# Cross-attention of a decoder layer: the add into x and the split of the maxima on GpSimd, and 13 maximum units ahead of the exponentials instead of 17

**Profiler page.** How to read it: one execution, slowest core, us unless ns; L and a number is a source line. 1 busy time by engine, 2 the same in 40 slices (tenths; PEclk the granted TensorE clock), 3 DMA queues, 4 the chain that set the end, 5 groups by cost and what they waited for, 6 DMA issues and landing times.

```text
span 978.3 us, 16123 instructions
## 1 busy us (share of the span) xinstructions
PE 914.2 (93%) x5278; PEld 522.4 (53%) x5279; DVE 555.0 (57%) x1007; ACT 387.5 (40%) x1053; POOL 188.1 (19%) x225
## 2 busy tenths in 40 slices
PE   5999999999999983899999999789999999999997
PEld 3677667667766752123223232355556666666654
DVE  6766776676677677877777877354212222222225
ACT  3543343344334344167777777531112222222210
POOL 3645322112112213000000000005711111111110
PEclk9999999999999987589999999979999999999999
DMA  6921220000000003313333330451221111111107
GB/s 204 221 64 44 61 68 5 16 5 16 14 13 16 7 1 106 88 56 109 108 95 92 89 104 1 152 168 64 97 53 47 43 43 43 43 43 43 43 26 269
DMA packets 71443, 67.97 MB, mean 69 GB/s; under 512 B 15986, under 2 KB 62482, under 8 KB 71410
## 3 DMA queue, kind: packets, MB, share of 16 engines
q1 hardware_dynamic: 68002, 58.20, 21.1%
q0 software_dynamic: 3408, 9.34, 2.7%
HBM read 44.48 MB, written 22.88 MB: 69 GB/s over the span
## 4 chain that ended last, share of the span: by engine, by line
PE 81%; DVE 6%; POOL 3%; issue 3%; ACT 3%; DMA 2%; SPq 1%; ACTq 0%; POOLq 0%; DVEq 0%
PE ps L1401 14%; PE ps L1415 7%; PE ps L1228 7%; PE ps L1235 7%; PE ps L1092 6%; PE ps L1076 6%; PE ps L1083 5%; PE ps L1210 5%; PE ps L1146 5%; PE ps L1134 4%; POOL xsort L584 3%; PE ps L1114 3%; PE ps L1123 3%; PE ps L1339 2%; PE ps L1407 2%
## 5 line engine op out<-in xcount | busy, mean ns | idle before, releaser
L858 DVE TENSOR_REDUCE xnm<-ps 128x2 f32<-128x1024 f32 x128 | 151.0, 1218 | 40.5 <-PE ps L1210 39.7
L620 ACT ACTIVATE region_a<-ps,nmax 128x128 f32<-128x128 f32 x256 | 90.7, 367 | 188.6 <-DVE nmax L787 188.6
L694 ACT ACTIVATE region_b<-ps 128x512 f32<-128x512 f32 x256 | 145.0, 594 | 49.2 <-PE ps L1228 45.2
L1401 PE MATMUL ps<-region_a,xn 128*128 x312 | 143.9, 604 | 0.1
L529 POOL TENSOR_TENSOR region_a<-region_a,rinv 128x512 f32<-128x512 f32 x64 | 66.7, 1041 | 239.6 <-DVE rinv L793 239.6
L1228 PE MATMUL ps<-region_b 98*128 98x512 bf16 x256 | 93.4, 395 | 13.1 <-ACT region_b L694 11.4
L1009 DVE TENSOR_TENSOR region_b<-region_b,ps 128x512 f32<-128x512 f32 x39 | 26.8, 687 | 137.8 <-ACT region_b L743 137.8
L1210 PE MATMUL ps<-region_b 96*128 96x512 bf16 x256 | 84.9, 418 | 7.7 <-DMA region_b<-scr_q 5.1
L1401 PEld LDWEIGHTS ps<-region_a,xn 128*128 128x128 f32 x312 | 56.1, 189 | 61.1 <-issue 58.0
L590 POOL DMA_INDIRECT ydst<-xn,dest x39 | 37.9, 972 | 207.4 <-ACT xn L749 207.4
L743 ACT ACTIVATE region_b<-ps 128x512 f32<-128x512 f32 x39 | 23.3, 597 | 135.9 <-PE ps L1401 135.9
(11 more groups left out here) (137 smaller groups left out, 1184.4 us busy)
## 6 DMA issues: line engine op xcount, KB each, us to landing
region_a<-in_L_ffn_w_dram SPq DMA_DIRECT2D x16, 512.0 KB, 3.3
region_b<-scr_k SPq DMA_DIRECT2D x96, 64.0 KB, 2.5
xsort<-zrow SPq DMA_DIRECT2D x1, 4992.0 KB, 22.4
xn<-xsort SPq DMA_DIRECT2D x39, 128.0 KB, 2.1
region_b<-in_L_ffn_w_dram SPq DMA_DIRECT2D x8, 512.0 KB, 8.0
region_a<-ydst SPq DMA_DIRECT2D x8, 512.0 KB, 7.3
region_a<-in_L_attn_w_qkv_dram SPq DMA_DIRECT2D x16, 192.0 KB, 2.8
scr_k<-region_b SPq DMA_DIRECT2D x24, 128.0 KB
```

The lines of the kernel that those rows point to most:

```text
L620: nc.scalar.activation(pr[:, b % 2, h, t, :], ps[:, SCORES + h, t * P:(t + 1) * P], ACT.Exp, bias=nmax[:, b % 2, j:j + 1], accum_out=rsum[ ...
L694: nc.scalar.activation(ex[:, k % 2, h, :], ps[:, 4 + u % 2, :], ACT.Exp).then_inc(ex_ready, 1)
L858: nc.vector.tensor_reduce(xnm[:, par, h, 2 * q2:2 * q2 + 2], ps[:, 2 * (u % 2):2 * (u % 2) + 2, :], AXX, ALU.max, negate=True).then_inc(nm ...
L1401: mm = nc.tensor.matmul(ps[:, bank, :], xgT[:, par, c, :], we[:, c, :], start=(c == 0), stop=(c == DC - 1))
```

**Timings so far.**

| | before |
|---|---|
| median of 3 runs | 981.89 us |
| the profiled execution's own time | 980.05 us |
| its span | 978.3 us |
| TensorE (PE) busy | 914.2 us, 93% |
| VectorE (DVE) busy | 555.0 us, 57% |
| ScalarE (ACT) busy | 387.5 us, 40% |
| GpSimd (POOL) busy | 188.1 us, 19% |
| in 424 to 598 us (repeated groups): PE, DVE, ACT, POOL busy | 166.82, 138.41, 130.00, 4.30 of 174 us |
| TensorE's granted clock in 384 to 396, 396 to 410, 410 to 424, 424 to 598 us | 0.50, 0.50, 0.61, 1.00 |
| the same in 598 to 612, 612 to 626, 626 to 645 us | 1.00, 0.88, 0.76 |

**Computes.**

```
x = x + window_attention(layernorm(x))            # 4 x 512 x 256, 16 heads
q = layernorm(x); k = v = ctx                      # cross-attention, 16 heads of 16
scores = einsum('bqnd,bknd->bnqk', q, k) / sqrt(16)
x = x + einsum('bnqk,bknd->bqnd', softmax(scores), v)
x = x + experts(layernorm(x))                      # router, 8 experts, top 2, a shared expert
```

**Change tried.**

`AHEAD` goes from 17 to 13. VectorE's `cross_split_max`, and the add at the end of its `cross_add`, go to GpSimd, which runs them in a loop over the groups with the copies of the values among them; `xo` gets two buffers. `turn_max` comes a step later in a group. In the last group but one the rows of the layer norm (`ln_rows`) come after the group's maxima on VectorE instead of ahead of them.

```diff
-AHEAD = 17
+AHEAD = 13
@@ GpSimd
+            def cross_split_max(n, par):
+                pool.wait_ge(nmax_ready, 8 * n + 8)
+                nc.gpsimd.tensor_tensor(xm2[:, par, 0, :, :], xnm[:, par, :, :], ones[:, 0:HG * QT].rearrange("p (h t) -> p h t", h=HG),
+                                        ALU.mult).then_inc(part1_ready, 1)
+                pool.wait_ge(part1_ready, n + 1)
+                nc.gpsimd.tensor_tensor(xm2[:, par, 1, :, :], xnm[:, par, :, :], xm2[:, par, 0, :, :],
+                                        ALU.subtract).then_inc(m2_ready, 1)
+            def cross_add(n, b, g):
+                pool.wait_ge(xo_ready, n + 1)
+                part_x = xs[:, bass.ds(b * QT, QT), g * HG * XD:(g + 1) * HG * XD]
+                nc.gpsimd.tensor_tensor(part_x, part_x, xo[:, g % 2, :, :, :].rearrange("p t h d -> p t (h d)"),
+                                        ALU.add).then_inc(x2_ready, 1)
+            first = (AHEAD + 1) // 8
+            for m in range(first):
+                cross_split_max(m, m % 2)
+            with pool.Fori(0, B - 1) as b:
+                for g in range(NG):
+                    n = b * NG + g
+                    cross_split_max(n + first, (g + first) % 2)
+                    if g == NG - 1:
+                        pool.wait_ge(pv_done, QT * (n + 1))
+                        values(b + 1)
+                    cross_add(n, b, g)
...
@@ VectorE
-                if u == 7:
-                    cross_split_max(n, par)
...
-                dve.wait_ge(xo_ready, n + 1)
-                part_x = xs[:, bass.ds(b * QT, QT), g * HG * XD:(g + 1) * HG * XD]
-                nc.vector.tensor_tensor(part_x, part_x, xo[:, :, :, :].rearrange("p t h d -> p t (h d)"),
-                                        ALU.add).then_inc(x2_ready, 1)
...
-            def cross_group(n, b, g, units=8):
+            def cross_group(n, b, g, units=8, beside=None):
                 for i in range(units):
                     w = AHEAD + 1 + i
                     cross_max(n + w // 8, (g + w // 8) % 2, w % 8)
+                if beside:
+                    beside()
                 cross_add(n, b, g)
...
-                if g == NG - 2:
-                    ln_rows(dve, 2, 0, NT - QT, 2 * B + 1)
-                cross_group((B - 1) * NG + g, B - 1, g, units_left(g))
+                cross_group((B - 1) * NG + g, B - 1, g, units_left(g),
+                            (lambda: ln_rows(dve, 2, 0, NT - QT, 2 * B + 1)) if g == NG - 2 else None)
                 if g == NG - 3:
                     dve.wait_ge(x2_ready, (B - 1) * NG)
                     ln_stats(dve, 2, 0, NT - QT, 2 * B + 1)
@@ TensorE, cross_group
-                        if i == 3 and more:
+                        if i == 4 and more:
                             turn_max(n + 1, (g + 1) % 2, left=0 if units == 8 else n)
```

More of the change, by code:

```diff
@@ L132, in decoder_layer @@
         xr = sb("xr", [P, QT, HG])
-        xo = sb("xo", [P, QT, HG, XD])
+        xo = sb("xo", [P, 2, QT, HG, XD])
         view = planner(region_a)
@@ L556, in _ @@
                                         ALU.subtract).then_inc(parts_ready, 1)
-            with pool.Fori(1, B) as b:
-                pool.wait_ge(pv_done, NG * QT * b)
-                values(b)
+            def cross_split_max(n, par):
[11 more added lines that the diff above has]
+            first = (AHEAD + 1) // 8
+            pool.wait_ge(route_consts_ready, 6)
+            for m in range(first):
[8 more added lines that the diff above has]
+                    cross_add(n, b, g)
+            for g in range(NG):
+                n = (B - 1) * NG + g
+                if n + first < B * NG:
+                    cross_split_max(n + first, (n + first) % 2)
+                cross_add(n, B - 1, g)
             def write_dest(i, t0, t1):
@@ L874, in cross_add @@
                 dve.wait_ge(xr_ready, n + 1)
-                nc.vector.tensor_tensor(xo[:, :, :, :], sums[:, :, :, 0:XD],
+                if g:
+                    dve.wait_ge(x2_ready, n)
+                nc.vector.tensor_tensor(xo[:, g % 2, :, :, :], sums[:, :, :, 0:XD],
                                         xr[:, :, :].unsqueeze(3).to_broadcast([P, QT, HG, XD]), ALU.mult).then_inc(xo_ready, 1)
-                dve.wait_ge(xo_ready, n + 1)
-                part_x = xs[:, bass.ds(b * QT, QT), g * HG * XD:(g + 1) * HG * XD]
-                nc.vector.tensor_tensor(part_x, part_x, xo[:, :, :, :].rearrange("p t h d -> p t (h d)"),
-                                        ALU.add).then_inc(x2_ready, 1)
             for w in range(AHEAD + 1):
                 cross_max(w // 8, w // 8 % 2, w % 8)
-            def cross_group(n, b, g, units=8):
+            def cross_group(n, b, g, units=8, beside=None):
                 for i in range(units):
```

**Effect.** Run time stayed within half a per cent, up by 0.28%.

The changed kernel took 986.41 us, median of 20 runs (984.06 to 988.18), against 982.31 us for 20 runs of the kernel before (981.28 to 987.76): ratio 1.0028, 95% interval 1.0016 to 1.004. In a second comparison it took 983.57 us (981.77 to 988.55) against 982.83 us: ratio 1.0009, 0.9995 to 1.0023. So it is the same or slower by a few tenths of a per cent.

What follows compares the result with a forecast made beforehand. In the cross-attention's repeated groups, TensorE's fixed order is held by ScalarE's exponentials, so only the two ends count: -4.7 + 5 = about +0.3 us, within the noise; forecast 982.5 us, between 977 and 988, within 0.5% at 0.68.

Steps and rivals of the forecast that it cites:

- The repeated groups at zero: Repeated cross-attention groups: TensorE is held by ScalarE's exponentials, so taking the add and split off VectorE gives 0.
- The start: Ahead of the first exponential: 13 maximum units instead of 17, at 1.18 us a unit, 4.7 us less.
- The last group but one: Far end of the cross-attention: two maxima behind the layer norm's statistics delay ScalarE's table load and TensorE's resumption, +5 us.
- The feared slower end: First group: clock rises no earlier, eating 3 to 4 us of the 4.7; 986 to 987 us; no separate chance given.

**Why the prediction was right.**

The forecast was no change, 982.5 us in a range of 977 to 988. The change took 986.41 us in one comparison and 983.57 us in the other, 1.0028 and 1.0009 of the kernel before: both in the range, and both within half a per cent of the kernel before.

**The main cause.** The time hardly moves because the change saves about 5 us at the start of the cross-attention and loses about 6 us in its last group but one. With four maximum units fewer ahead of the first exponential, the first group ended 33.65 us after the first unit, against 38.76: -5.11. The last group but one took 22.42 us against 16.33: +6.09. The 13 repeated groups gave -0.20 in all and the last one -0.23; together +0.55 us (254.31 against 253.76). The forecast had -4.7, +5 and 0, in sum +0.3 us. The mechanisms are the forecast ones; that the sum is nearer than its terms is luck, since their errors partly cancel.

**How far the loss is the order on VectorE.** With 13 units the last two maxima stand on VectorE behind 5.1 us of layer-norm statistics, and the split, TensorE's turn, ScalarE's copy and its square roots follow them in a chain; TensorE stood 4.38 us for the split. Putting the statistics behind those two maxima, and nothing else, took the group from 22.42 and 22.25 to 19.09 us and the cross-attention from 254.31 and 253.87 to 251.22 us. So some 3.2 us of the loss are that order, shown by a run. The other 2.8 us stay when the order is turned round, for then the statistics begin later and the square root waits 1.52 us for them. With 15 or 17 units ahead no maximum is left for that group, and it took 17.04 and 16.87 us: nearly the whole loss hangs on the two maxima that share VectorE with the statistics. A second run with 15 units, in which GpSimd copied the values ahead of the split, took 18.16 us there, with a granted clock of 0.66 from 614 to 624 us against 0.83 in the first.

**The repeated groups at zero.** Taking the add (0.43 us) and the split (0.35 us) off VectorE gave nothing, since TensorE waits for ScalarE there: 13.46 us before, 13.44 after, 13.45 with both put back on VectorE. VectorE's gain became a wait of its own: it stood 0.45 us for scores.

**The start.** It was put at 4 x 1.18 = 4.7 us from VectorE's pace of maxima. The first exponential's scores came 4.53 us earlier. The other 0.6 us came behind them: from these scores to the first turn of the sums it was 17.55 us instead of 18.13, and the full granted clock came 8.4 us behind them instead of 9.7. In all eight profiles this stretch is longer the later the full clock comes in it, from 17.1 us (7.6 us behind the scores) to 18.5 us (10.8 us).

**The last group but one.** It was put at 5 us: one more maximum and no add ahead of the statistics, 5.1 us of statistics, two maxima, the split at 0.6 us, turn and copy at 1.0 us. The chain held row by row, and the term was undersized by 1.1 us. The end of ScalarE's copy was forecast 11.54 us after the turn of the group before and came 12.16 us after it. Of these 0.6 us, 0.35 are the start of the statistics, put 2.5 us after that turn and measured at 2.9: the turned sums stood until 2.26 us after it for VectorE to finish its maxima, where before VectorE took them up after 0.69 us. Another 0.2 are the turn and the copy, 1.2 us instead of 1.0; the split took its 0.5 to 0.6 us. So the table was loaded 5.63 us later rather than 5. The other 0.46 us came behind TensorE's return: from there to the turn of the sums it took 6.77 us rather than 6.31, at a granted clock of 0.61 rather than 0.73.

**The feared slower end.** The rival had the granted clock rise no earlier than before, so that the first group eats 3 to 4 us of the start's saving, and put the time at 986 to 987 us. The 986.41 us of the first comparison are that time, but not for that reason: the clock rose near 417.8 us instead of 420.9, though this execution began the stage 2.7 us later, and the start saved its 5.1 us.

**What is left over.** By the medians the change took 4.1 us more in one comparison and 0.7 us more in the other, and the cross-attention accounts for +0.55 and +0.11 us of that in the traces. The rest lies where the two kernels have the same instructions. Part of it is chance: two executions of the changed kernel differ by 2.3 us behind the cross-attention and by 1.8 us in when it begins. Behind the cross-attention the first of them keeps within 0.3 us of the kernel before until 320 us after the last turn of the sums and is 3.3 us behind at 326 us; its granted clock there was 0.50 (971.0 to 973.9 us), where the kernel before had 1.00 at the same work (967.7 to 970.6 us). Over whole executions the changed kernel's granted clock was 0.958 to 0.965 in the first comparison, median 0.962, and 0.960 to 0.967 in the second, median 0.965. Why it was lower in the first is not shown. All seven profiles of kernels with the change or parts of it begin the cross-attention 1.0 to 2.7 us later than the one profile of the kernel before; with a single trace of that kernel it stays open whether that is chance too. One such stretch is a wait of 1.04 us for a load of the projection's weights near 56 us, which the trace before does not have.

**Two prices on the way.** GpSimd took 0.73 us for the add that VectorE did in 0.43 us. The Trainium skill, "GPSIMD Engine Reference", section "Engine selection", says GpSimd is about twice as slow for operations with two inputs; this trace shows 1.7 times, and no engine waited for it in a repeated group. The two table loads around the roots took 1.28 us each, and from the first load to the next exponential it was 2.81 us (613.86 to 616.67) with the root of 0.21 us between. The Trainium skill, "ScalarE: Activation LUTs", section "What ACT_TABLE_LOAD costs", gives about 1.28 us for a load, which the trace bears out, and a drain of 1.38 us with each, which it does not show: there is no room for it in the 2.81 us.

**What to carry to other kernels.**

Starting the pipeline with less work ahead does not remove that work: ask where the units come out at the other end, and what else is queued on that engine there. In an engine with a fixed order a small operation that others wait for must not stand behind a long one that nobody needs yet; two maxima and 5 us of statistics in one queue cost what four units had saved. And look at each engine's own order after moving work to it: with 15 units a split that was ready later held up the copies behind it on GpSimd and cost three groups 0.8 us each.

**What was not expected.**

The same program differs by about 2 us in stages that no edit touched. In the stretch from 966 to 978 us the granted clock was 0.72 and 0.86 of full speed in two executions of the changed kernel, and 1.00 in the run with the statistics behind the maxima and in the first one with 15 units. In the router stretch 48 small matmuls took 7.62 and 9.24 us in two kernels with the same work there. An effect of 2 us in a kernel of 980 us is read from the stage in the trace; the whole times, which spread over 3 to 8 us in each set of runs, hardly show it.
